# Cross-attention keys made inside the first chunk of the routing step, from split operands; values first in the prologue; norms from rounded squares

## The diff under test

The key units leave the prologue and are made during the 13 steps of the first chunk, each out of five fp32r matmuls of rounded and remaining parts (of the context, already split for layer 0, and of the weights, split into a new tile KA). The prologue becomes one stream: six value tiles, then value tiles and maxima alternating. Every norm matmul, in all stages, reads squares and a head mask rounded to fp32r. Loads and the splits of CLO and CN change their place accordingly.

```diff
+    MAXES = TPC * len(pcs)
+    FIRST_MAX = [(tt, p) for half in range(2) for tt in range(TPC) for p in (2 * half, 2 * half + 1)]
+    START = [("v", n) for n in range(6)]
+    for n in range(6, LT):
+        START += [("max", 2 * (n - 6)), ("max", 2 * (n - 6) + 1), ("v", n)]
+    START += [("max", n) for n in range(2 * (LT - 6), MAXES)]
+    CONTEXT_KEYS = {1: [("k", 0)], 2: [("k", 1)], 4: [("norm", 0), ("k", 2)], 5: [("k", 3)],
+                    7: [("norm", 1), ("k", 4)], 8: [("k", 5)], 10: [("norm", 2), ("k", 6)], 11: [("k", 7)],
+                    12: [("norm", 3)]}
+    def context_bank(e):
+        return 6 + CONTEXT_ORDER.index(e) % 2
...
-    stage1 = [("v", kt, 0, 0) for kt in range(LT)]
-    for i, (n, w) in enumerate(pcs):
-        stage1 += [("k", n, w, mm) for mm in range(2)]
-        stage1 += [("max", i * len(pcs) + p, 0, 0) for p in range(len(pcs))]
-        stage1 += [("norm", i, w, 0)]
...
-        sp.wait_ge(S["ctx_lo"], 1)
+        sp.wait_ge(S["ctx_lo"], 2)
         for i, n in enumerate(("Wu", "Wr", "Wn")):
...
-            act.activation(SQ[:, mm, 0:w], PS[:, bank, 0:w], ACT.Square, bias=bias).then_inc(S["squares"], 1)
+            act.activation(SQ[:, mm, 0:w].bitcast(F32R), PS[:, bank, 0:w], ACT.Square, bias=bias).then_inc(S["squares"], 1)
...
+        act.wait_ge(S["cols_loaded"], 64)
+        act.wait_ge(S["half_bias"], 1)
+        for c in range(2):
+            ins = act.activation(KA[:, 2 * c, :].bitcast(F32R), CAKV[:, 0, c, :], ACT.Identity)
+        ins.then_inc(S["ctx_hi"], 1)
...
+        def context_keys(n):                       # ScalarE, after each step's exponentials
+            for e in CONTEXT_KEYS.get(n, ()):
+                if e[0] == "k":
+                    act.wait_ge(S["ctx_unit"], LT + e[1] + 1)
+                    split(CK + e[1], context_bank(e), pcs[e[1] // 2][1], e[1] % 2, col("L1_xattn_ca_bk", e[1] % 2))
...
-                ins = pe.matmul(PS[0:HEADS, bank, 0:w], headsum[:, mm, :], SQ[:, mm, 0:w],
-                                start=(mm == 0), stop=(mm == 1))
+                ins = pe.matmul(PS[0:HEADS, bank, 0:w + w % 2], headR[:, mm, :].bitcast(F32R),
+                                SQ[:, mm, 0:w + w % 2].bitcast(F32R), start=(mm == 0), stop=(mm == 1))
...
+        def context_keys(n):                       # TensorE, after each step's scores
+            for e in CONTEXT_KEYS.get(n, ()):
+                bank, i = context_bank(e), e[1]
+                if e[0] == "norm":
+                    take(bank, S["norms_taken"], i + 1)
+                    norm(i, pcs[i][1], bank)
+                    continue
+                take(bank, S["squares"], i + 1)
+                if i == 0:
+                    pe.wait_ge(S["ctx_lo"], 3)
+                (n_, w), mm = pcs[i // 2], slice(i % 2 * P, (i % 2 + 1) * P)
+                out_, keys = PS[:, bank, 0:w + w % 2], slice(n_, n_ + w + w % 2)
+                pe.matmul(out_, KA[:, 0, mm].bitcast(F32R), CHI[:, 0, keys].bitcast(F32R), start=True, stop=False)
+                pe.matmul(out_, KA[:, 1, mm].bitcast(F32R), CHI[:, 0, keys].bitcast(F32R), start=False, stop=False)
+                pe.matmul(out_, KA[:, 0, mm].bitcast(F32R), CLO[:, 0, keys].bitcast(F32R), start=False, stop=False)
+                pe.matmul(out_, KA[:, 2, mm].bitcast(F32R), CHI[:, 1, keys].bitcast(F32R), start=False, stop=False)
+                pe.matmul(out_, KA[0:HALF, 2, mm].bitcast(F32R), CLO[0:HALF, 1, keys].bitcast(F32R),
+                          start=False, stop=True).then_inc(S["ctx_unit"], 1)
...
         negmax(0)
+        ve.wait_ge(S["ctx_hi"], len(CTX_PARTS))
+        ve.tensor_tensor(CLO[:, 0, :].bitcast(F32R), ctxT[:, 0, :], CHI[:, 0, :], ALU.subtract)
+        ve.tensor_tensor(CLO[0:SUM, 1, :].bitcast(F32R), ctxT[0:SUM, 1, :], CHI[0:SUM, 1, :], ALU.subtract) \
+            .then_inc(S["ctx_lo"], 1)
...
+        ve.tensor_copy(headR[:].bitcast(F32R), headsum[:])
+        ve.wait_ge(S["ctx_hi"], len(CTX_PARTS) + 2)
+        ve.tensor_tensor(KA[:, 1, :].bitcast(F32R), CAKV[:, 0, 0, :], KA[:, 0, :], ALU.subtract)
+        ve.tensor_tensor(KA[HALF:P, 2, :].bitcast(F32R), CAKV[HALF:P, 0, 1, :], KA[HALF:P, 2, :],
+                         ALU.subtract).then_inc(S["ctx_lo"], 1)
```

More of the change, by code:

```diff
@@ L140, in build @@
     headsum = m.new("headsum", [P, 2, HEADS], F32)
+    headR = m.new("headR", [P, 2, HEADS], F32)
     cols = m.new("cols", [P, NCOL + 2], F32)
@@ L183, in build @@
     ONES = m.put("ONES", [P, LPAD], F32, oW1)
+    KA = m.put("KA", [P, 3, D], F32, oW1)
     hF = m.put("hF", [P, 2, 2 * CHUNK], F32, oP)
@@ L280, in build @@
     CK, SQK, CQ = 0, 2 * CHUNKS, 6 * CHUNKS
[L282 to L288, removed]
-    pcs = pieces(L)
-    stage1 = [("v", kt, 0, 0) for kt in range(LT)]
-    for i, (n, w) in enumerate(pcs):
-        stage1 += [("k", n, w, mm) for mm in range(2)]
-        stage1 += [("max", i * len(pcs) + p, 0, 0) for p in range(len(pcs))]
-        stage1 += [("norm", i, w, 0)]
-    stage1 = numbered(stage1)
+    pcs = pieces(L)
+    MAXES = TPC * len(pcs)
[7 more added lines that the diff above has]
+                    12: [("norm", 3)]}
+    CONTEXT_ORDER = [e for n in sorted(CONTEXT_KEYS) for e in CONTEXT_KEYS[n]]
+    def context_bank(e):
+        return 6 + CONTEXT_ORDER.index(e) % 2
     stage3, taken3, done3 = [], [], []
@@ L331, in max_bank, with max_tile @@
     def max_bank(m):
-        return 2 + m % 2 if m >= TPC * len(pcs) else (4, 5, 7)[m % 3]
+        return 2 + m % 2 if m >= MAXES else (4, 5, 7)[m % 3]
+    def max_tile(m):
+        return FIRST_MAX[m] if m < MAXES else divmod(m % MAXES, len(pcs))
     def rows_bank(b):
@@ L345, in max_share @@
         return [first + m for m in ((0, 1, 2, 3, 4, 5), (6, 7, 8, 9, 10, 11), (12, 13, 14, 15))[j - 1]]
[L347 to L352, removed]
     def part_buffer(u):
@@ L410, in load_xt, with load_context @@
                 .then_inc(S["xt_loaded"], 16)
-        sp.dma_start(WQ[:], d["Wq"].rearrange("(c p) n -> p c n", p=P)).then_inc(S["xt_loaded"], 16)
-        load_xt(0)
-        for i, (n, w) in enumerate(CTX_PARTS):
+        def load_context(i):
+            n, w = CTX_PARTS[i]
             sp.dma_start(ctxT[:, 0, n:n + w], d["ctxT"][0:P, n:n + w]).then_inc(s_ctx[i], 16)
@@ L418, in _ @@
                     .then_inc(s_ctx[i], 16)
[L419 to L424, removed]
+        sp.dma_start(WQ[:], d["Wq"].rearrange("(c p) n -> p c n", p=P)).then_inc(S["xt_loaded"], 16)
+        load_xt(0)
+        load_context(0)
+        sp.dma_start(CAKV[:, 1, 0], d["cav"][0:P, :]).then_inc(S["cakv_loaded"], 16)
+        sp.dma_start(CAKV[0:HALF, 1, 1], d["cav"][P:CTX, :]).then_inc(S["cakv_loaded"], 16)
+        sp.dma_start(CABV[:], d["cabv"].partition_broadcast(P)).then_inc(S["cakv_loaded"], 16)
+        load_context(1)
+        sp.dma_start(CAKV[:, 0, 0], d["cak"][0:P, :]).then_inc(S["cols_loaded"], 16)
+        for half in range(2):
+            sp.dma_start(CAKV[half * HALF:(half + 1) * HALF, 0, 1], d["cak"][P:CTX, :]).then_inc(S["cols_loaded"], 16)
+        sp.dma_start(cols[:], d["cols"]).then_inc(S["cols_loaded"], 16)
         sp.dma_start(CN32[:, 0:LT - 1, :], d["ctx1"][0:(LT - 1) * P, :].rearrange("(k p) n -> p k n", p=P)) \
@@ L611, in _ @@
         gp.wait_ge(S["pads_cleared"], 2)
-        gp.memset(CAKV[HALF:P, :, 1, :], 0.0).then_inc(S["pads_cleared"], 1)
+        gp.memset(CAKV[HALF:P, 1, 1, :], 0.0).then_inc(S["pads_cleared"], 1)
         gp.wait_ge(S["pads_cleared"], 3)
@@ L662, in _ @@
     def _(act):
[L663 to L666, removed]
         def split(u, bank, w, mm, bias):
@@ L695, in shift_row @@
                            ACT.Identity).then_inc(S["l0_shift"], 1)
-        act.wait_ge(S["pads_cleared"], 2)
-        act.activation(CLO[SUM:SUM + 1, 1, :].bitcast(F32R), ONES[SUM:SUM + 1, :], ACT.Identity)
+        act.wait_ge(S["pads_cleared"], 1)
         for i, (n, w) in enumerate(CTX_PARTS):
@@ L707, in _ @@
                     q_hi(0, mm)
+        act.wait_ge(S["pads_cleared"], 2)
+        act.activation(CLO[SUM:SUM + 1, 1, :].bitcast(F32R), ONES[SUM:SUM + 1, :], ACT.Identity) \
+            .then_inc(S["half_bias"], 1)
         act.wait_ge(S["cn_loaded"], 32)
@@ L711, in _ @@
             .then_inc(S["ctx_hi"], 1)
[L712 to L717, removed]
-        shift_row(0)
+        act.wait_ge(S["cols_loaded"], 64)
[3 more added lines that the diff above has]
+        ins.then_inc(S["ctx_hi"], 1)
+        for c in range(2):
+            act.mul(sm(BRH + c), col("L0_xattn_b_r", c), 0.5).then_inc(S["half_bias"], 1)
+        act.wait_ge(S["half_bias"], 3)
+        shift_row(0)
+        def context_keys(n):
[3 more added lines that the diff above has]
+                    split(CK + e[1], context_bank(e), pcs[e[1] // 2][1], e[1] % 2, col("L1_xattn_ca_bk", e[1] % 2))
         def h_taken(i):
@@ L812, in slot, with piece @@
                 return
-            exps(n)
+            def piece(n):
+                exps(n)
+                context_keys(n)
```

(93 more changed lines are left out.)

## The program it belongs to

```python
# layer 0
tok = input_tokens @ W_proj + b_proj                 # 1601 context rows
scores = einsum('bnd,bsd->bns', prev_states, tok) / sqrt(D)
attn = softmax(scores)
routed = einsum('bns,bsd->bnd', attn, tok)
# ... LayerNorm of states and of routed, gates u and r, candidate, LayerNorm
# layer 1
x = x + _mha(h, h, sa_wq, ...)                       # self-attention, 16 heads of 16
x = x + _mha(ln2(x), context, ...)                   # cross-attention
#   inside: k = context @ wk.T + bk ; v = context @ wv.T + bv
x = x + gelu(ln3(x) @ mlp_w1.T + b1) @ mlp_w2.T + b2
```

## Baseline

| | before |
|---|---|
| median of 3 runs | 1566.8 us (1558.41 to 1567.27) |
| profiled execution, its own time | 1568.23 us |
| its span in the trace | 1566.6 us |
| TensorE busy over the span | 1448.3 us, 92% |
| ScalarE busy | 1097.1 us, 70% |
| VectorE busy | 566.9 us, 36% |
| chain that ended last | TensorE 72%, ScalarE 16%, VectorE 6% |
| TensorE busy, 0 to 80 us | 8.84, 15.42, 12.13 and 15.96 of each 20 us |
| TensorE busy, 80 to 120 us | 19.12 and 20.00 of each 20 us |
| granted clock, 0 to 120 us by 20 us | 1.00, 0.83, 0.75, 0.83, 0.91, 1.00 |

### Profiler output for the unedited kernel

How to read it: one execution, slowest core, us unless ns; L and a number is a source line. 1 busy time by engine, 2 the same in 40 slices (tenths; PEclk the granted TensorE clock), 3 DMA queues, 4 the chain that set the end, 5 groups by cost and what they waited for, 6 DMA issues and landing times.

```text
span 1566.6 us, 20551 instructions
## 1 busy us (share of the span) xinstructions
PE 1448.3 (92%) x7958; PEld 630.5 (40%) x7958; DVE 566.9 (36%) x1340; ACT 1097.1 (70%) x1344; POOL 49.0 (3%) x63
## 2 busy tenths in 40 slices
PE   6798989998777999999999999899899999999998
PEld 4275867776532222322322322232232432432346
DVE  2454757576643022231330331233222142133223
ACT  3233344444336999999999999688788797788852
POOL 2100000001010000000000000000000000000000
PEclk9798999999888999999999999899899999999999
DMA  9400000100137700010010154501000100000000
GB/s 273 178 15 14 1 1 16 39 1 28 49 107 121 129 14 12 12 43 19 12 38 14 29 79 102 114 21 48 12 16 7 35 12 12 18 18 1 3 12 14
DMA packets 34968, 66.00 MB, mean 42 GB/s; under 512 B 6186, under 2 KB 20012, under 8 KB 34124
## 3 DMA queue, kind: packets, MB, share of 16 engines
q1 hardware_dynamic: 29500, 43.18, 12.5%
q0 software_dynamic: 5360, 21.37, 3.8%
HBM read 42.63 MB, written 22.02 MB: 41 GB/s over the span
## 4 chain that ended last, share of the span: by engine, by line
PE 72%; ACT 16%; DVE 6%; issue 3%; DMA 1%; SPq 1%; DVEq 0%; POOL 0%; ACTq 0%; POOLq 0%
PE PS L1291 22%; PE PS L1274 16%; ACT PX L871 14%; PE PS L1342 4%; PE PS L1352 3%; PE PS L1327 2%; PE PS L911 2%; PE PS L1079 2%; PE PS L1091 2%; PE PS L1082 2%; PE PS L1012 2%; PE PS L1048 1%; PE PS L1049 1%; PE PS L1050 1%; PE PS L1310 1%
## 5 line engine op out<-in xcount | busy, mean ns | idle before, releaser
L871 ACT ACTIVATE PX<-PS 128x1024 f32<-128x1024 f32 (+1 forms) x928 | 884.4, 1039 | 140.7 <-PE PS L1274 89.2
L1291 PE MATMUL PS<-PX,V 128*32 128x512 f32 (+1 forms) x3712 | 501.1, 612 | 5.0 <-ACT PX L871 3.0
L1274 PE MATMUL PS<-QST,stack 50*128 50x512 f32 (+1 forms) x1856 | 386.1, 473 | 21.3 <-issue 15.8
L1274 PEld LDWEIGHTS PS<-QST,stack 50*128 50x128 f32 (+1 forms) x1856 | 156.3, 186 | 423.6 <-ACT PX L871 339.6
L1291 PEld LDWEIGHTS PS<-PX,V 128*32 128x32 f32 (+1 forms) x3712 | 73.8, 108 | 152.6 <-issue 126.9
L1834 DVE COPY OT<-PS 128x512 f32<-128x512 f32 x32 | 22.1, 692 | 308.4 <-PE PS L1291 307.2
L745 ACT ACTIVATE PH<-PS 128x512 fp32r<-128x512 f32 (+1 forms) x52 | 31.1, 599 | 78.7 <-PE PS L1032 78.4
L1352 PE MATMUL PS<-W,HIDT 128*128 128x256 f32 x192 | 52.3, 419 | 9.8 <-ACT HIDT L857 9.8
L1342 PE MATMUL PS<-HC,W 128*128 128x512 f32 x96 | 53.2, 641 | 0.0
L1861 DVE RECIPROCAL REC<-REC 128x256 f32<-128x256 f32 x30 | 52.6, 1753 | 1.0
L1352 PEld LDWEIGHTS PS<-W,HIDT 128*128 128x128 f32 x192 | 37.1, 203 | 34.7 <-issue 30.0
(11 more groups left out here) (182 smaller groups left out, 1482.4 us busy)
## 6 DMA issues: line engine op xcount, KB each, us to landing
QST<-q_parts SPq DMA_DIRECT2D x192, 64.0 KB
q_parts<-PARTS POOLq DMA_DIRECT2D x16, 512.0 KB, 3.6
stack<-k_parts SPq DMA_DIRECT2D x24, 200.1 KB, 6.8
stack<-k_parts SPq DMA_DIRECT2D x18, 256.0 KB
k_parts<-KPARTS POOLq DMA_DIRECT2D x8, 512.0 KB, 3.2
v_cross<-V POOLq DMA_DIRECT2D x1, 3328.0 KB, 11.2
V<-v_cross SPq DMA_DIRECT2D x2, 1664.0 KB, 13.4
k_parts<-PARTS POOLq DMA_DIRECT2D x6, 512.0 KB, 3.3
```

What stands on the lines that cost most here:

```text
L871: act.activation(PX[0:kr, (2 * t + half) % 4, :, :], PS[0:kr, slot:slot + 2, :], ACT.Exp, scale=SCALE).then_inc(at["exp"], 1)
L1274: ins = pe.matmul(PS[0:kr, 2 * (n % LOOK) + jj, :], KST[a][lo:lo + NROW, pair, kt * P:kt * P + kr].bitcast(F32R), QST[lo:lo + NROW, pair, ...
L1291: ins = pe.matmul(PS[32 * j:32 * j + 32, 6, :], V[0:kr, kt, 2 * (g // 2 * GH + j) + g % 2, :], PX[0:kr, (2 * t + j // 2) % 4, j % 2, :], s ...
```

## Expected

The prediction took the value store, awaited by the first exponential, as the new limit, with TensorE nearly always busy afterwards. 42 us won less 9 us given back nets 33; norms add 8: 1566.8 - 33 - 8, about 1526 us, range 1510 to 1545.

## Timing with the edit

The edit saved 3.2% of the run time.

The changed kernel takes 1516.3 us in the median of four runs (1512.68 to 1518.93), the kernel before 1567.0 us; the ratio is 0.9679 with a 95% interval of 0.9656 to 0.9702, so 50.7 us less. So what is counted on the two traces adds up to 55.6 us, 4.9 us more than the medians differ by.

The account below looks back on a forecast made before the run.

Parts of the forecast that it names:

- all that stands behind it: Norms outside the first chunk: 5 us from seven self-attention norms, 3 us from the first one and four in cross-attention.
- Start of the steps: First chunk: the third step's scores, at 88 us before, start near 46 us, so 42 us won.
- the store of the values: Ahead of the first exponential: named the new limit, issued near 32 us, taking about 11.2 us, to 43 or 44.
- Overlap of the keys: First chunk's steps: six full key units cost 6.9 us, two short units and the norms some 2 us more: 9 us.
- Norms: Self-attention: seven norms fall from 12.8 us to about 3.5; TensorE isn't always the limit, so 5 us gained.
- The rest: Cross-attention: its four norms, together with the first norm, give 3 us.
- The other side: First chunk: 3 us lost at each of 12 insertions, value store 10 us late, near 1568 us; within 1% 0.04, slower 0.02.

## Looking back

### Why the prediction was right on the total, and where its steps missed

Predicted were 1526 us with a range of 1510 to 1545, measured 1516.3 us. The direction and the mechanism were right: the main cause is that the first chunk's steps start 43 to 45 us earlier, because the fp32 keys and norms no longer stand ahead of them. The gain is 50.7 us instead of 41. Counted on the profiled executions, the start won 1.2 us more than predicted, the keys among the steps cost 4.8 us more, the stretch from step 12 to step 18, which the prediction didn't count, won 9.8 us, and all that stands behind it 16.4 us instead of 8; the 4.9 us by which the traces lie further apart than the medians go off again. The errors have both signs, so that the total came this near is in part luck.

Undone one at a time, the place of the keys among the steps is worth 16.2 us, the rounded norms 15.1 us and the order of statistics and shift row 4.9 us. If these parts add up, some 14 us are left, which no run undid by itself: key units out of five rounded matmuls, and the prologue's new order of values, maxima and loads.

- **Start of the steps.** Predicted was a third step near 46 us, 42 us earlier; it started at 45.0 us, and by the same matmul of the step the lead is 43.2 us (88.47 to 45.30). Values by 30.6 us, remaining parts by 35.6 us and the first exponential at 43.8 us also came as forecast (33, 37 and 43 to 44 us). But the reason named for it, the store of the values, isn't the limit alone. From the first score to the third TensorE in the changed kernel has 0.19 us of idle time; it does two steps' scores, two query units and the first key unit, part of it at the low clock. With the values stored in two parts and the next input loaded earlier, the first exponential came at 39.7 us, the third step only about 1 us earlier, and the time stayed at 1516.9 us. By luck two limits fell on the same microsecond, of which only one was named.
- **Overlap of the keys.** The prediction charged 9 us to the steps for them; the lead fell by 13.8 us from step 2 to step 12. Two things were missing. A full key unit was counted as five starts 0.23 us apart, 1.15 us, and takes 1.45 us: from step 2 to step 11 the changed kernel needs 39.2 us, and the kernel with keys and norms all ahead of the first step 28.8 us, like the kernel before, so five full units, a short one and three norms cost 10.4 us. And from step 11 to step 12 another 3.4 us are lost, 0.8 in a second short unit and 2.35 in a wait of TensorE for VectorE, whose statistics of X stand denser there (with that undone the lead at step 12 was 2.2 us larger). Moving the keys among the steps still pays: put ahead of the steps, from the same split operands, they made the kernel 16.2 us slower (1532.5 us) and the third step 28.9 us later. TensorE then waits 3.3 us longer for the split weights than the changed kernel's first score waits for its operands, and 2 us for ScalarE's squares in every piece of 7.0 us, at a clock of 0.66 to 0.71.
- **The overlooked term.** The change also moves VectorE's statistics of X forward and lets ScalarE make the next chunk's shift row before the first normalised state. The prediction didn't count it and called TensorE nearly always busy after the first score, from windows that ended at 120 us. In the kernel before, TensorE stood still for 5.2 us ahead of step 13, with ScalarE's shift row behind a wait for those statistics, and went on at a granted clock of 0.74. Between the steps 12 and 18 the changed kernel wins 9.8 us. With this part undone it wins 2.0 us there and takes 1521.2 us in all (+4.9; 5.5 us by the trace at the last step); alone in the kernel before, it brings 3.9 us, a ratio of 0.9971 [0.9957, 0.9985]. It is about half of the missing 9.7 us. The earlier statistics and the earlier shift row were only moved together.
- **Norms.** Outside the first chunk 8 us were predicted, 5 of them for seven self-attention norms that were read as 12.8 us in a window from 390 to 500 us. That window holds five norms and not seven, and two of them ran at the low clock:

```profile
392.47 3.60 PE L911 MATMUL PS<-SQ,headsum 128*16 128x512 f32 x4 [4.23 <-DVE small L1508]
...
439.27 1.89 PE L911 MATMUL PS<-SQ,headsum 128*16 128x512 f32 x4
...
449.17 3.55 PE L911 MATMUL PS<-SQ,headsum 128*16 128x512 f32 x4 [4.14 <-DVE small L1508]
...
467.83 1.89 PE L911 MATMUL PS<-SQ,headsum 128*16 128x512 f32 x4
...
473.66 1.88 PE L911 MATMUL PS<-SQ,headsum 128*16 128x512 f32 x4 [0.30 <-ACT SQ L677]
```

With fp32 norms in the changed kernel the time is 1531.4 us, 15.1 us more. Its trace is 17.6 us longer: 2.6 us arise up to step 12, 1.7 us at the self-attention's first norms among the steps, 6.3 us in the tail of layer 0 and 5.5 us in the attentions. Another 1.5 us arise between the steps 12 and 18 and aren't the norms' own: behind a wait of 1.90 us that both kernels have, the clock fell in this execution (0.65 from 114 to 116 us, 0.50 to 118) and stayed at 1.00 in the changed kernel's. So some 11 us (15.1 less the 4.1 up to step 18) stand against the 8. The prediction took only 5 of the 9 us that it had for its seven norms, because TensorE isn't always busy in the tail of layer 0; the six norms there give TensorE some 9 us less to do, and 6.3 came through.
- **The rest.** In the attentions the three profiled kernels with fp32 norms (before, before with early statistics, changed with fp32 norms) need 1080.6 to 1082.0 us from the first self-attention score to the end of the span, and the five with rounded norms 1073.7 to 1077.1 us. Four norms stand there, each in two halves of 0.95 us against 0.33 us, together 5 us. The prediction had 3 us for these and one more.
- **The other side.** The feared loss of 3 us at each of 12 insertions didn't come: in the changed kernel TensorE waits only twice from step 2 to step 12, 0.22 and 2.35 us, so a key unit adds little more than its own time. Nor did the store end late: it landed 12.3 us after its issue, as forecast. When it was started earlier, beside the input loads, it was a load, XT, that landed late.

A norm before and after, TensorE's timelines at the full clock, with the row behind each (the distance of the starts is what counts):

```profile
439.27 1.89 PE L911 MATMUL PS<-SQ,headsum 128*16 128x512 f32 x4
441.09 1.98 PE L1012 MATMUL PS<-hF,SAW 128*128 128x512 f32 x4
```

```profile
52.91 0.62 PE L926 MATMUL PS<-SQ,headR 128*16 128x512 f32 x2
53.37 0.39 PE L1012 MATMUL PS<-CHI,KA 128*128 128x512 f32 x1
```

1.82 us against 0.46 us for the same two products, a quarter. The Trainium skill, FP8 and Floating Point Precision, TensorE Precision Notes, says that true FP32 takes 4 passes through the array; by that rule a rounded norm costs a quarter, and the traces agree. For a key unit the same comparison gives less, as five rounded matmuls replace two fp32 ones: 1.45 us from the first of a unit to what stands behind it (41.34 to 42.79), against 1.8 us (two units in 3.6).

### What to carry to other kernels

Work that several engines pass on to each other (product, square, split, store) costs its turns when it stands alone, and little more than its own matmul time when it is laid between steps that keep TensorE busy: here 28.9 us against 10.4 (3.3 of the 28.9 us are a wait for one operand that nothing else hid). Before pricing a change, read the waits of the whole stage behind it and every small reordering in the diff: an in-order engine that makes a small, urgent row behind a wait for something else held up TensorE for 5 us, and a few moved lines gave 4 to 5 us. Before dividing a sum of busy times by a count, list the rows: the clock under each row, and how many there are, set what a piece costs. When a wait looks like the new limit, see what the waiting engine's supplier does meanwhile; if it is busy all the time, shortening the wait brings nothing.

### What the runs showed of the hardware that wasn't expected

Starting a store earlier made the kernel slower. The first 2.0 MB of the value store, issued by GpSimd at 22.7 us instead of 31.4, ran beside the input loads, which SyncE issues. X, a load of 2 MB issued at 19 us in both, needed 14.7 us to land instead of 10.4, and XT, 512 KB, needed 12.8 us instead of 7.9 and was issued 3.3 us later too; the kernel lost 8.9 us. With XT issued ahead of X and of the store it landed in 5.5 us, X in 16.6 us, which nothing waited for, and the loss was gone. The Trainium skill, DMA: Bandwidth & Descriptors, Issuing engines are not separate DMA queues, says that transfers started by the scalar, sync or gpsimd engine all run on the same 16 DMA engines and interleave. By that rule a store started earlier can hold up loads of another engine's queue, and the two runs agree.

A pause can cost twice. Behind the 5.2 us gap of the kernel before, TensorE's granted clock was 0.74 from 130 to 140 us, a mixture of 1.2 and 2.4 GHz, while the changed kernel, which has no such gap, had 1.00 over the same steps. Windows of before and of the changed kernel, with sums of busy time by engine, granted clock and DMA share:

```profile
130.00:140.00 10.00, 10.00 (x29) 6.01 (x28) 2.08 (x3) 3.53 (x7) 0.00 (x0) 0.74 0.01 2
```

```profile
95.00:105.00 10.00, 10.00 (x37) 6.45 (x37) 2.61 (x4) 5.38 (x10) 0.00 (x0) 1.00 0.04 13
```

Both windows are full of matmuls by their busy time, but the slower one holds 29 of them and the other 37. Ten microseconds at 0.74 instead of 1.00 are worth 2.6 us by these two figures (an estimate), and closing a gap of 5.2 us gave 7.7 to 7.8 us between the steps 12 and 18.

It doesn't always. In the profiled execution of the changed kernel a wait of 2.35 us ahead of step 12 left the clock at 1.00. In that of the kernel with the store in two parts and the earlier XT the same wait, as long and ahead of the same matmul, was followed by 0.50, the level of 1.2 GHz, from 87 to 93 us; this kernel was 0.8 us ahead of the changed one at step 11 and 1.8 us behind it at step 12. TensorE's rows and the windows behind them, first of the changed kernel, then of the other:

```profile
87.91 0.30 PE L1012 MATMUL PS<-CHI,KA 128*128 128x66 f32 x1 [2.35 <-DVE small L1542]
```

```profile
88.00:94.00 6.00, 6.00 (x34) 4.28 (x35) 2.65 (x8) 2.50 (x7) 2.67 (x3) 1.00 0.09 22
```

```profile
87.14 0.42 PE L1014 MATMUL PS<-CHI,KA 128*128 128x66 f32 x1 [2.36 <-DVE small L1544]
```

```profile
87.00:93.00 6.00, 5.86 (x17) 4.45 (x18) 2.00 (x7) 0.73 (x3) 0.72 (x1) 0.50 0.04 11
```

So two traces can differ by 2 to 3 us in a stretch where the kernels do the same, and a step of that size between them says nothing of an edit before the clock in both has been read.
